# Attention scores on 32 rows, two heads side by side, and one 1024-wide maximum in double banks

### What is the reference?

```python
B, S, d = x.shape                                # 4, 1024, 128
H, Dh = (N_HEADS, HEAD_DIM)                      # 16, 8
q = (x @ Wq + bq).reshape(B, S, H, Dh).transpose(0, 2, 1, 3)
k = (x @ Wk + bk).reshape(B, S, H, Dh).transpose(0, 2, 1, 3)
v = (x @ Wv + bv).reshape(B, S, H, Dh).transpose(0, 2, 1, 3)
q = apply_rope(q, rope)
k = apply_rope(k, rope)
scores = jnp.einsum('bhqd,bhkd->bhqk', q, k) / math.sqrt(Dh)
attn = jax.nn.softmax(scores, axis=-1)
out = jnp.einsum('bhqk,bhkd->bhqd', attn, v)
out = out.transpose(0, 2, 1, 3).reshape(B, S, d)
return out @ Wo + bo

x = x + 0.5 * _L0_ffn_ref(_layernorm(x), ...)
x = x + _L0_attn_ref(_layernorm(x), ...)
x = x + 0.5 * _L0_ffn_ref(_layernorm(x), ...)
```

### What does the change do?

The maximum of one head and 128 queries goes over both key halves at once: two products into a double bank, then one reduction of 128 x 1024 straight into the negated maximum; the four banks make two such double slots, and the transposed maxima and the output use one slot each too. A position takes one such maximum (two in positions 0, 2 and 4 of group 0), ahead of its two scores, where the kernel before alternated them. The score product contracts the 32 rows of its head's slot alone, so the two scores of a position lie on different rows of the array. The score ring keeps its three banks.

```diff
--- before.py
+++ after.py
@@ -964,15 +964,11 @@
         head_scaled = ph.sem("head_scaled")
         out_done = ph.sem("out_done")
 
-        UNITS = HG * QT * 2
+        UNITS = HG * QT
         PAIRS = HG // PAIR
         POS = PAIRS * KT
         EXPS = PAIR * POS
 
-
-        def unit(u):
-            j, rest = divmod(u, 2 * QT)
-            return j, rest // 2, rest % 2
 
         OWN_AFTER = OWN_FIRST + RING - 2
 
@@ -1004,6 +1000,8 @@
 
         S_RING = RING // 2
         A_RING = RING - S_RING
+
+        A_SLOTS = A_RING // 2
 
 
 
@@ -1020,7 +1018,7 @@
         coming = [(t, u) for t in range(1, G) for u in range(UNITS)]
         for g in range(G - 1):
             for p in range(POS):
-                at_once = 3 - p % 2 if g == 0 and p < 12 else 2
+                at_once = 2 if g == 0 and p in (0, 2, 4) else 1
                 if g == G - 2 and not coming:
                     at_once = 0
                 a_uses[g][p] = [coming.pop(0) for n in range(at_once)]
@@ -1029,15 +1027,21 @@
                 a_uses[g][OUTPUT_AT].append((g, OUTPUT))
         assert not coming
 
-        EARLY = 2
+        EARLY = 1
         a_order = [use for g in range(G) for p in range(POS) for use in a_uses[g][p]]
 
         def place(t, u):
 
             return a_order.index((t, u))
 
+        def a_wide(n):
+            return ring_ps[:, n % A_SLOTS * 2:n % A_SLOTS * 2 + 2, :]
+
         def a_bank(n):
-            return ring_ps[:, n % A_RING, :]
+            return a_wide(n)[:, 0, :]
+
+        def slot(j):
+            return slice(j * SLOT, (j + 1) * SLOT)
 
         def s_bank(n):
             return ring_ps[:, A_RING + n % S_RING, :]
@@ -1148,17 +1152,20 @@
 
                     dve.wait_ge(max_ready, t)
                 dve.wait_ge(a_filled, n + 1)
-                j, q, h = unit(u)
-                dve.tensor_reduce(neg_max_part[:, h, q, j:j + 1], a_bank(n), AX.X, ALU.max,
+                j, q = divmod(u, QT)
+                dve.tensor_reduce(neg_max[:, q, j:j + 1], a_wide(n).rearrange("p h s -> p (h s)"), AX.X, ALU.max,
                                   negate=True).then_inc(a_drained, 1)
 
             cols = max_cols[:, :, :].rearrange("p q (j c) -> p q j c", c=SLOT)
 
             def max_columns(t):
 
-                for out in (neg_max[:, :, :], cols[:, :, :, ROWS - 1].bitcast(F32R)):
-                    dve.tensor_tensor(out, neg_max_part[:, 0], neg_max_part[:, 1], ALU.min).then_inc(max_joined, 1)
-                dve.wait_ge(max_joined, 2 * (t + 1))
+                if t == 0:
+                    for out in (neg_max[:, :, :], cols[:, :, :, ROWS - 1].bitcast(F32R)):
+                        dve.tensor_tensor(out, neg_max_part[:, 0], neg_max_part[:, 1], ALU.min).then_inc(max_joined, 1)
+                else:
+                    dve.tensor_copy(cols[:, :, :, ROWS - 1].bitcast(F32R), neg_max[:, :, :]).then_inc(max_joined, 1)
+                dve.wait_ge(max_joined, t + 2)
                 dve.tensor_tensor(cols[:, :, :, 2 * ROWS - 1], neg_max[:, :, :], cols[:, :, :, ROWS - 1],
                                   ALU.subtract).then_inc(max_ready, 1)
 
@@ -1338,19 +1345,21 @@
 
             def maximum(t, u):
                 n = place(t, u)
-                j, q, h = unit(u)
-
-                wait(pe, a_drained, n - A_RING + 1)
+                j, q = divmod(u, QT)
+
+                wait(pe, a_drained, n - A_SLOTS + 1)
                 if u == 0:
                     pe.wait_ge(query_placed[t % 2], 16 * PARTS * (t // 2 + 1))
-                if (q, h) == (0, 0):
+                if q == 0:
                     pe.wait_ge(key_placed[j], placed(t))
-                pe.matmul(a_bank(n), query[t % 2][:, q * P:(q + 1) * P], keys[t % len(keys)][h][:, j, :],
-                          start=True, stop=True).then_inc(a_filled, 1)
+                for h in range(2):
+                    ins = pe.matmul(a_wide(n)[:, h, :], query[t % 2][:, q * P:(q + 1) * P], keys[t % len(keys)][h][:, j, :],
+                                    start=True, stop=True)
+                ins.then_inc(a_filled, 1)
 
             def turn_max(t):
                 n = place(t, TURN)
-                wait(pe, a_drained, n - A_RING + 1)
+                wait(pe, a_drained, n - A_SLOTS + 1)
                 pe.wait_ge(max_ready, t + 1)
                 for q in range(QT):
                     ins = pe.transpose(a_bank(n)[:, q * P:(q + 1) * P], max_cols[:, q, :], ident)
@@ -1382,7 +1391,9 @@
                     if n == 0:
                         pe.wait_ge(exp_done, g * EXPS + PAIR * max(p - WIDE + 1, 0))
                     out = wide_bank(p)[:, n, :]
-                pe.matmul(out, keys[g % len(keys)][k // QT][:, pair * PAIR + n, k % QT * P:(k % QT + 1) * P], query_max[:, g % 2, :],
+                j = pair * PAIR + n
+
+                pe.matmul(out, keys[g % len(keys)][k // QT][slot(j), j, k % QT * P:(k % QT + 1) * P], query_max[slot(j), g % 2, :],
                           start=True, stop=True).then_inc(s_filled, 1)
 
             def sums(g, k):
@@ -1402,7 +1413,7 @@
 
                 if s < G - 2:
 
-                    pe.wait_ge(a_drained, place(s + 1, OUTPUT) - A_RING + 1)
+                    pe.wait_ge(a_drained, place(s + 1, OUTPUT) - A_SLOTS + 1)
                 for q in range(QT):
                     pe.wait_ge(head_scaled, s + 1 + (q if s == G - 1 else 0))
                     ins = pe.matmul(out_tile(s, q), head_sum[:, s % 2, q * P:(q + 1) * P], kept.wo[:, s, :],
@@ -1414,8 +1425,9 @@
                 make(u)
 
             for n in range(EARLY):
-                u = [v for v in start if bank_of(v) == n % A_RING][-1]
-                pe.wait_ge(start_drained(u), start_count(u))
+                for b in range(2):
+                    u = [v for v in start if bank_of(v) == b][-1]
+                    pe.wait_ge(start_drained(u), start_count(u))
                 take(0, 0, n)
             make(start[-1])
 
@@ -1423,11 +1435,11 @@
                 for p in range(POS):
                     k, pair = divmod(p, PAIRS)
 
+                    if (g, p) != (0, 0):
+                        take(g, p, 0)
                     for n in range(PAIR):
                         score(g, p, n)
-                        if (g, p) != (0, 0) or n >= EARLY:
-                            take(g, p, n)
-                    for n in range(PAIR, len(a_uses[g][p])):
+                    for n in range(1, len(a_uses[g][p])):
                         take(g, p, n)
                     if p == 0 and g > 0:
                         sums(g - 1, KT - 1)
```

### Where does the old version spend its time?

How to read it: one execution, slowest core, us unless ns; L and a number is a source line. 1 busy time by engine, 2 the same in 40 slices (tenths; PEclk the granted TensorE clock), 3 DMA queues, 4 the chain that set the end, 5 groups by cost and what they waited for, 6 DMA issues and landing times. The chain is left out here.

```text
span 316.6 us, 4016 instructions; the slowest of 8 cores (314.8 to 316.6 us)
## 1 busy us (share of the span) xinstructions
PE 297.7 (94%) x1357; PEld 203.8 (64%) x1357; DVE 232.5 (73%) x436; ACT 194.0 (61%) x285; POOL 30.5 (10%) x35
## 2 busy tenths in 40 slices
PE   8869999999999968999799999999999999999993
PEld 3547888788888746678555555554633477788871
DVE  3579989687879997728899989889722075466774
ACT  1598686886875802630076667566679706988670
POOL 3010070000100006317000001001001010000000
PEclk9979999999999995959999999999999999999998
DMA  5936905043231100012100000100000000232101
GB/s 134 261 84 118 293 20 154 16 76 53 35 67 28 47 9 25 5 26 46 28 24 26 2 23 24 29 0 0 2 1 0 2 1 0 55 115 66 34 2 33
DMA packets 14135, 15.55 MB, mean 49 GB/s; under 512 B 2019, under 2 KB 8716, under 8 KB 13988
## 3 DMA queue, kind: packets, MB, share of 16 engines
q1 hardware_dynamic: 14116, 15.31, 19.8%
HBM read 12.63 MB, written 0.31 MB: 41 GB/s over the span
## 5 line engine op out<-in xcount | busy, mean ns | idle before, releaser
L583 DVE TENSOR_TENSOR ffn_h_lo<-ffn_h,ffn_h_hi 128x1024 fp32r<-128x1024 f32 x48 | 58.6, 1222 | 25.6 <-ACT ffn_h_hi L725 25.4
L719 ACT ACTIVATE ffn_h<-ffn_h_ps,kept_b_col 128x512 f32<-128x512 f32 x96 | 61.1, 684 | 24.7 <-PE ffn_h_ps L99 24.7
L1286 ACT ACTIVATE kept_region<-attn_ring_ps 128x512 f32<-128x512 f32 x96 | 50.5, 606 | 40.1 <-PE attn_ring_ps L1385 39.8
L99 PE MATMUL ffn_h_ps<-kept_turned,kept_w_hi 128*128 128x512 f32 x192 | 65.7, 404 | 3.1 <-ACT ffn_h L719 3.1
L1152 DVE TENSOR_REDUCE kept_neg_max_part<-attn_ring_ps 128x1 f32<-128x512 f32 x96 | 59.8, 680 | 7.9 <-PE attn_ring_ps L1348 7.8
L725 ACT ACTIVATE ffn_h_hi<-ffn_h 128x1024 fp32r<-128x1024 f32 x48 | 50.5, 1057 | 1.0 <-PE ffn_y_ps L99 1.0
L99 PEld LDWEIGHTS ffn_h_ps<-kept_turned,kept_w_hi 128*128 128x128 f32 x192 | 36.8, 191 | 12.7 <-issue 3.5
L99 PE MATMUL ffn_h_ps<-kept_turned,kept_w_lo 128*128 128x512 f32 x96 | 38.4, 400 | 0.0
L99 PE MATMUL ffn_y_ps<-ffn_h_hi,kept_w_hi 128*128 128x512 f32 x96 | 38.4, 400 | 0.0
L99 PE MATMUL ffn_y_ps<-ffn_h_lo,kept_w_hi 128*128 128x512 f32 x96 | 38.0, 396 | 0.0
L99 PE MATMUL ffn_y_ps<-ffn_h_hi,kept_w_lo 128*128 128x512 f32 x96 | 38.0, 395 | 0.0
(11 more groups left out here) (161 smaller groups left out, 350.0 us busy)
## 6 DMA issues: line engine op xcount, KB each, us to landing
ffn_c_wide<-combine_weights SPq DMA_DIRECT2D x24, 256.0 KB, 4.2
kept_region<-in_W SPq DMA_DIRECT2D x16, 256.0 KB, 6.5
kept_rope<-in_rope SPq DMA_DIRECT2D x1, 1024.0 KB
kept_x_all<-in_x SPq DMA_DIRECT2D x2, 256.0 KB, 5.6
kept_turned<-kept_high_k SPq DMA_DIRECT2D x24, 16.0 KB
attn_key<-kept_high_k SPq DMA_DIRECT2D x24, 16.0 KB
kept_region<-in_W SPq DMA_DIRECT2D x1, 320.0 KB
kept_first_query<-kept_high_q SPq DMA_DIRECT2D x4, 64.0 KB, 2.1
```

Source lines behind the costliest of these rows:

```text
L99: ins = pe.matmul(out, lhs[a], rhs[b], start=start and n == 0, stop=stop and n == len(pairs) - 1)
L583: dve.tensor_tensor(h_lo[:, i % 2, c], h[:, i % H_RING, c], h_hi[:, i % 2, c].bitcast(F32), ALU.subtract).then_inc(lo_ready, 1)
L719: act.activation(h[:, i % H_RING, c, :], h_ps[:, c, :], ACT.Gelu_apprx_tanh, bias=kept.b_col[:, e * HC + c:e * HC + c + 1]).then_inc(gelu_ ...
L1286: act.activation(prob[:, k % 2, pair * PAIR + n, :], s_bank(g * EXPS + PAIR * p + n), ACT.Exp, scale=SCALE).then_inc(exp_done, 1)
```

### How fast was the old version?

| | |
|---|---|
| time, median of 3 | 318.71 us (318.55 to 319.39) |
| the profiled execution: its time, and the span of its slowest core | 318.58 us, 316.6 us |
| spans of the cores | 314.8 to 316.6 us |
| mean granted clock of the cores | 0.964 to 0.970 |
| PE busy | 297.7 us (94%) |
| DVE busy | 232.5 us (73%) |
| ACT busy | 194.0 us (61%) |
| scores, PE, 128 x 512 out, x80 and x48 | 427 and 422 ns each |
| maxima, PE, 128 x 512 out (the largest group of them, x48) | 394 ns each |
| maxima, DVE, 128 x 512, x96 | 59.8 us, 680 ns each |
| exponentials, ACT, 128 x 512, x96 | 50.5 us, 606 ns each |

### Did it help?

Slower: a run takes 3.6% more time than it did.

The changed kernel takes 330.47 us (median of 4, 328.46 to 332.84) against 319.05 us before (median of 4, 318.55 to 319.84), a ratio of 1.0358 with a 95% interval of 1.0285 to 1.0432: 11.4 us slower.

The account below looks back on a forecast made before the run. It took TensorE, without gaps, to bound the key blocks, with the loop through ScalarE taking back what TensorE saves. Sum: 318.7 + 1.6 + 1.0 - 1.4 = 319.9 us, range 314.8 to 322.8.

Parts of the forecast that it names:

- 1.6 us for the blocks of groups 1 and 2: Key blocks of groups 1 and 2: 3.1 us instead of 3.04, put at +0.1 us for each of 16 blocks.
- 1.0 us for group 0: Group 0: three positions carry a second double maximum, the third waits for a 1.15 us reduction; +1.0 us.
- 1.4 us in the last group: Last group, without maxima: side-by-side scores let ScalarE fill most of its idle time; at most 1.5 us, likely -1.4.
- the clock at nothing: Whole kernel: the granted clock, 1.00, was not expected to fall; no time was added.
- Two scores side by side: Key block: two heads on their own 32 rows take one issue slot, 0.46 us less TensorE work, if run at once.
- The loop through the first exponential: Key block: fourth score needs the first exponential's end, goes out about 1.2 us after the first; block 3.1 us.
- The way to the other side: TensorE wakes sooner, maxima run ahead: block 2.95 us, group 0 loses nothing, 315.2 us; faster by over 0.3%: 0.31.

### Why was the prediction wrong?

It said 319.9 us with a range to 322.8; the kernel took 330.47 us. The main cause of the outcome is that TensorE, which sets the pace of groups 0 to 2 of the attention, got slower and not faster: by the double banks and the order of products, by the changes between 32-row and 128-row products, and by a lower clock on top. From the first group to the last value sums the slowest core of the changed kernel took 108.9 us, 12.8 us more than the kernel before. Of these, 6.1 us belong to the double banks and the order (102.2 us with 128-row scores put back, against 96.1), 0.9 us to the 32-row scores at full clock (103.1 us), and 5.8 us to the clock. By the times of the whole kernel, 326.5 us with 128-row scores put back, the same split reads 7.4 and 4.0 of 11.4 us, but in that run the slowest core reached the attention 2.7 us later, so the two shares are less sure there.

The prediction added 1.6 us for the blocks of groups 1 and 2, 1.0 us for group 0, took off 1.4 us in the last group, and put the clock at nothing. At full clock the changed kernel shows 5.4, 3.0 and -1.4 us, and its slowest core lost 5.8 us more to the clock. Of the 5.4 us, 2.4 came with the 32-row scores; 3.0 stayed with 128-row scores put back. Two steps failed, the first and the last below, both terms put at nothing; one was sized too small.

- Two scores side by side would take one issue slot instead of two, 0.46 us less TensorE work per block, and a change of rows would cost nothing. This is the step that failed in the sum of a block. The pair does run at once (0.50 us, as one product), but each change between 128 and 32 rows costs 0.2 us: with 32-row scores alone, alternating with 128-row maxima, starts lay 0.43 us apart where 0.23 us stood. A block of the changed kernel takes 3.33 us; with 128-row scores 3.14 us. Groups 0 to 2 lose 3.0 us by it (83.2 against 80.2 us) at full clock, the last group, where no maxima stand between, gains 2.1. The Trainium skill states both halves: slices on distinct row groups run concurrently ("TensorE: Matmul & The Clock Gate", Why this matters for your kernels), and "Changing tiling mode (not just tile) drains the TensorE" ("TensorEngine Tiling (Array Packing)", Key Properties). The trace agrees with the first at 0.50 us for the pair; the 0.2 us for a change fit the second.
- The loop through the first exponential would set the block at 3.1 us, since both maxima stand ahead of both scores. As a mechanism right. That order alone, in the kernel before, made a block 3.13 us and groups 1 and 2 1.6 us longer, which is the 1.6 us of the sum; with 128-row scores in the changed kernel the block was 3.14 us, and with the maxima moved between the scores 3.03 to 3.06 us. In the changed kernel itself the delays at the row changes cover most of that wait, of which 0.14 us is left.
- Group 0 would lose 1.0 us to its second double maxima, and nothing was put down for the double banks elsewhere. Mis-sized. Moving those maxima gave back 0.8 us. But with double banks, 128-row scores and the maxima between them groups 0 to 2 still took 78.6 us against 74.8: 3.8 us, 2.0 of them in group 0. One slot of two now serves each maximum, each transposition and each output, and I put the 3.8 us down to next uses that wait for a reduction of 1.2 us. Two such waits, behind the transposed maxima and at the output product, cost 0.9 us together where they were read; how the 3.8 us divides over all of them was not taken apart.
- The last group would gain 1.4 us. It gained 1.4 us (19.9 against 21.3 us) on the core at full clock, in part by luck: with nothing but 32-row scores in that group the gain was 2.1 us, more than the 1.5 us that the prediction allowed, and the order of products gives 0.7 us of it back. On the slowest core, where the clock fell, 0.3 us of the gain was left.
- The granted clock would not fall. Wrong, and in microseconds the largest miss. Seven of eight cores fell to 0.50 for some us; the slowest took 5.8 us longer than the full-clock core over the same stretch. The 32-row scores bring it: with 128-row scores no core fell in the attention, although TensorE had the same 0.4 us waits for VectorE in group 0; with 32-row scores in the last group only, three of eight cores fell there; with 32-row scores alone in all groups all eight cores fell to 0.50 for most of groups 0 to 2, and the kernel took 418.4 and 419.0 us. Whether the fewer rows of a product do it, or the array's time lost at the row changes, is not separated by these runs.

The way to the other side needed a block of 2.95 us; the changed kernel's took 3.33. By its own terms it came to 315.9 us (318.7, less 1.4 for 16 blocks and 1.4 for the last group), not 315.2.

### What carries over to other kernels?

Products on part of the rows paid here only where no full-row maxima stood between them: count the changes of row count in the steady loop first, and charge each with what a trace shows (here 0.2 us, nearly a whole 512-column product). Two double banks are not four banks: what else goes through that ring then waits for the longer reduction. And in a loop paced by TensorE, check the granted clock of every core after any change that thins its products, since the slowest core ends the kernel.

### What did the runs show of the hardware?

- A product of 128 x 512 outputs goes out 0.23 us after one with the same rows, and 0.43 us after one with another row count where every product changes it, at a granted clock of 1.00; at 0.50 the products of that kernel lay 0.72 us apart. Where two products of a kind stand together, the 0.2 us shows as 0.1 us ahead of the first and 0.1 us behind it.
- Scores of two heads, and in the last group of four, each on its own 32 rows and in its own bank, take 0.50 to 0.51 us together, as long as one.
- While 32-row and 128-row products alternated, the granted clock stayed at 0.50 (1.2 GHz) for 88 us on end (164 to 252 us) on all eight cores, although TensorE had work: the windows of core 3 show 8.00 of 8.00 us busy with 17 to 21 products, where the kernel before has 45 or 46 from 164 to 180 us, at a clock of 1.00. A busy share of TensorE told nothing of either.
- One reduction of 128 x 1024 over two banks takes 1.18 us in a row of them (2.36 for two), against 1.23 us for two of 512 (2.45 for four): 0.05 us saved.
